# A first feed-forward stage that adds onto a stored residual, with the shared join on TensorE and the reciprocal roots on ScalarE

## The edit

Before the first feed-forward's work, the residual is stored into `ys` (16 DMAs); GpSimd waits for these, and its result scatters then add onto the rows in DRAM. The rows are fetched straight into `h`, and VectorE's addition of them goes. The shared part's TensorE group begins with a product of `h` with the identity, so that the sum stands in PSUM, and ScalarE copies it into `h` instead of VectorE's addition. The reciprocal roots, a power on GpSimd, become Ln and Exp on ScalarE.

```diff
-def fetch_rows(sp, g, ys, b, par):
-    sp.dma_start(g.yg[:, par, :, :], ys[...]).then_inc(g.y_in[par], 16)
+def fetch_rows(sp, g, ys, b):
+    if b > 1:
+        sp.wait_ge(g.y_in[b % 2], 16 * (b // 2))
+    sp.dma_start(h_rows(g, b), ys_rows(ys, b)).then_inc(g.y_in[b % 2], 16)
...
# first feed-forward, SyncE, behind the weight loads
+            for b in range(B):
+                sp.dma_start(ys_rows(ys, b), h_rows(g, b)).then_inc(h_kept, 16)
...
# its result scatters, GpSimd
                 pool.indirect_dma_start(ys[:, :], bass.IndirectOffsetOnAxis(ap=ydest[:, n:n + 1], axis=0),
-                                        yo[:, r, :], None, bounds_check=YROWS - 1, oob_is_err=False).then_inc(y_out[r], 16)
+                                        yo[:, r, :], None, bounds_check=YROWS - 1, oob_is_err=False,
+                                        compute_op=ALU.add).then_inc(y_out[r], 16)
+            pool.wait_ge(h_kept, 16 * B)
...
# second attention, SyncE
-                if not isinstance(k, int) or k + 5 < B:
-                    sp.wait_ge(y_added, k + 4)
-                    fetch_rows(sp, g, ys, k + 5, 1 - s.par)
+                if k + 5 < B:
+                    fetch_rows(sp, g, ys, k + 5)
...
# TensorE
                     for it in range(2):
+                        b = k - 1
+                        pe.matmul(pG[0:HT, D * it:D * it + D], ident[0:HT, 0:HT],
+                                  h[:, D * (2 * b + it):D * (2 * b + it) + D], start=True, stop=False)
                         mm = pe.matmul(pG[0:HT, D * it:D * it + D], a[:, HT * it:HT * it + HT], swd[:, :],
-                                       start=True, stop=True)
+                                       start=False, stop=True)
...
# ScalarE: power(s) stands behind the decay weights and ahead of the silu
+            def power(s):
+                if s.later:
+                    act.wait_ge(eps3, s.k + 4)
+                if s.now:
+                    act.wait_ge(eps4, s.k + 1)
+                other = 2 * ((s.k + 3) % 2)
+                parts = [other] * s.later + [1] * s.now
+                at = slice(min(parts), max(parts) + 1)
+                act.activation(logs[:, at, :], rstd[:, at, :], ACT.Ln).then_inc(log_set, 1)
+                act.wait_ge(log_set, s.k + 4)
+                act.activation(rstd[:, at, :], logs[:, at, :], ACT.Exp, scale=-0.5).then_inc(powered, 1)
...
+                if s.gone:
+                    act.wait_ge(sdn_full, k - 1)
+                    act.copy(h[:, 2 * D * (k - 2):2 * D * (k - 1)], pG[0:HT, :]).then_inc(sh_added, 1)
...
# VectorE
-            def add_shared(s, k):
-                dve.wait_ge(sdn_full, k - 1)
-                dve.tensor_tensor(h_tile(k - 2), pG[0:HT, :], h_tile(k - 2), ALU.add).then_inc(sh_added, 1)
...
-                dve.wait_ge(y_in[1 - s.par], 16 * (s.half + 2 + s.par))
-                dve.tensor_tensor(h_tile(b), h_tile(b), yg[...], ALU.add).then_inc(y_added, 1)
-                statistics(b, 0, y_added, stat3, mv3, eps3)
+                statistics(b, 0, stat3, mv3, eps3)
...
# GpSimd
-                pool.tensor_tensor(at, at, g.mhalf[...], ALU.pow).then_inc(powered, 1)
...
-                    pool.tensor_tensor(scrap[0:1, 6 + s.par:7 + s.par], scrap[0:1, 2:3], scrap[0:1, 3:4], ALU.add)
+                    wait_for(pool, paused, k - 2)
+                    pool.tensor_tensor(scrap[0:1, 6:7], scrap[0:1, 2:3], scrap[0:1, 3:4], ALU.add).then_inc(paused, 1)
                     scatter(s.slot(2), 0)
                     scatter(s.slot(2), 1)
-                if s.later or s.now:
-                    power(s)
```

More of the change, by code:

```diff
@@ L110, in before, with h_rows, ys_rows @@
         return Step(self.i, 0) if self.par else Step(self.i - 1, 1)
-def fetch_rows(sp, g, ys, b, par):
-    sp.dma_start(g.yg[:, par, :, :], ys[bass.ds(b * N + 1, N), :].rearrange("(t p) d -> p t d", t=2)).then_inc(g.y_in[par], 16)
+def h_rows(g, b):
+    return g.h[:, 2 * D * b:2 * D * b + 2 * D].rearrange("p (t d) -> p t d", t=2)
+def ys_rows(ys, b):
+    return ys[b * N + 1:b * N + 1 + N, :].rearrange("(t p) d -> p t d", t=2)
+def fetch_rows(sp, g, ys, b):
+    if b > 1:
+        sp.wait_ge(g.y_in[b % 2], 16 * (b // 2))
+    sp.dma_start(h_rows(g, b), ys_rows(ys, b)).then_inc(g.y_in[b % 2], 16)
 def load_rows1(sp, g, xe, e, r, arrived):
@@ L859, in stage_ffn0 @@
         W_IN = 16 * (2 * E0 + 2)
-        gate_in, w_in = g.gate_in, sem("b_w_in")
+        gate_in, w_in, h_kept = g.gate_in, sem("b_w_in"), sem("b_h_kept")
         ln_stat, ln_mv, ln_eps, ln_pow, ln_done = (sem("b_" + n) for n in ("ln_stat", "ln_mv", "ln_eps", "ln_pow", "ln_done"))
@@ L1177, in _ @@
                 sp.wait_ge(y_out[r], 16 * (TILES0 // RING))
-            fetch_rows(sp, g, ys, 0, 0)
-            fetch_rows(sp, g, ys, 1, 1)
+            fetch_rows(sp, g, ys, 0)
+            fetch_rows(sp, g, ys, 1)
         @block.tensor
@@ L1386, in stage_attention1 @@
             g.wraw, g.graw, g.wd, g.nbd, g.oscale, g.dcst, g.attention1_in)
-        wqk, wvo, gT, yg = g.wqk, g.wvo, g.gT, g.yg
+        wqk, wvo, gT = g.wqk, g.wvo, g.gT
         stats = sb("stats", [HT, 2, 2, 6])
@@ L1390, in stage_attention1 @@
         rstd = sb("rstd", [HT, 3, 2])
+        logs = sb("logs", [HT, 3, 2])
         shift = sb("shift", [HT, 2])
@@ L1432, in stage_attention1 @@
         y_in = g.y_in
-        y_added, stat3, mv3, eps3, norm3, negated, shifted = sems("y_added stat3 mv3 eps3 norm3 negated shifted")
-        powered = sem("c_powered")
+        stat3, mv3, eps3, norm3, shifted = sems("stat3 mv3 eps3 norm3 shifted")
+        powered, log_set, paused = sem("c_powered"), sem("c_log_set"), sem("c_paused")
         t3_full, t3_out, g_full, g_out, v_full, v_out = sems("t3_full t3_out g_full g_out v_full v_out")
@@ L1634, in step @@
                     e.then_inc(wgt_set, 1)
+                if s.later or s.now:
+                    power(s)
                 if s.past:
@@ L1654, in h_tile, with statistics @@
                 return h[:, bass.ds(b * (2 * D) + D * it, D)]
-            def statistics(b, n, added, stat, aggregated, eps):
-                dve.wait_ge(added, b + 1)
+            def statistics(b, n, stat, aggregated, eps):
+                if n:
+                    dve.wait_ge(o_added, b + 1)
+                else:
+                    dve.wait_ge(y_in[b % 2], 16 * (b // 2 + 1))
                 for it in range(2):
@@ L1729, in add_rows @@
                 b = k + 3
-                dve.wait_ge(y_in[1 - s.par], 16 * (s.half + 2 + s.par))
-                dve.tensor_tensor(h_tile(b), h_tile(b), yg[:, 1 - s.par, :, :].rearrange("p t d -> p (t d)"), ALU.add).then_inc(y_added, 1)
-                statistics(b, 0, y_added, stat3, mv3, eps3)
+                statistics(b, 0, stat3, mv3, eps3)
             def decay_gate(s, k):
@@ L1745, in add_retention @@
                                          op0=ALU.mult, op1=ALU.add).then_inc(o_added, 1)
-                statistics(k, 1, o_added, stat4, mv4, eps4)
+                statistics(k, 1, stat4, mv4, eps4)
             def choose(s, k):
@@ L1805, in step @@
                         place(s, k)
-                    add_shared(s, k)
                 if s.past:
@@ L1826, in _ @@
         def _(pool):
[L1827 to L1837, removed]
             def scatter(q, it):
@@ L2163, in audio_tower @@
         g.gT = sb("gT", [128, DC, E1])
-        g.yg = sb("yg", [HT, 2, 2, D])
         stage_ffn0(nc, g, w, xs, ys, xe, acc, out)
```

## The computation

```python
h = tok(x)                                   # (16, 250, 256)
h = h + attn0(layernorm(h))
h = h + ffn0(layernorm(h))                   # one of 8 experts per token
h = h + attn1(layernorm(h))                  # decaying causal weights
h = h + ffn1(layernorm(h))                   # routed (4 of 32) + shared

# ffn0:  y = gelu(x @ W1[e] + b1[e]) @ W2[e] + b2[e],  e = argmax(softmax(x @ Wg + bg))
# shared part of ffn1:  (silu(g) * u) @ shared_w_down,  [g, u] = x @ shared_w_gate_up
# layernorm:  (x - mean) / sqrt(var + 1e-5)
```

## Baseline

| | |
|---|---|
| median of 3 runs | 1255.39 us |
| profiled execution, its own time | 1256.97 us |
| its span | 1255.1 us |
| TensorE busy, share of the span | 1027.9 us, 82% |
| GpSimd busy | 894.2 us, 71% |
| VectorE busy | 793.7 us, 63% |
| ScalarE busy | 637.9 us, 51% |
| first feed-forward's result scatters, first to last start | 730.0 to 816.9 us |
| sequences' shared parts added, first to last start | 863.8 to 1065.0 us |

### Its profile

How to read it: one execution, slowest core, us unless ns; L and a number is a source line. 1 busy time by engine, 2 the same in 40 slices (tenths; PEclk the granted TensorE clock), 3 DMA queues, 4 the chain that set the end, 5 groups by cost and what they waited for, 6 DMA issues and landing times. The chain is left out here.

```text
span 1255.1 us, 25256 instructions
## 1 busy us (share of the span) xinstructions
PE 1027.9 (82%) x6866; PEld 813.5 (65%) x6867; DVE 793.7 (63%) x3430; ACT 637.9 (51%) x1857; POOL 894.2 (71%) x926
## 2 busy tenths in 40 slices
PE   6679999999999999999867599948888885488840
PEld 3457777777777777777656477737776674466630
DVE  4676777777777777777478544437888876143423
ACT  2277777777777777777711133325565553122210
POOL 0788889999988989989437535514787878477870
PEclk9799999999999999999965699969999997699985
DMA  5100111101111112000072333232343211399979
GB/s 177 39 16 18 52 52 52 50 10 40 50 51 50 51 50 90 19 1 2 1 217 71 95 98 107 87 112 60 110 127 96 55 25 21 81 239 236 228 124 396
DMA packets 90589, 108.50 MB, mean 86 GB/s; under 512 B 25680, under 2 KB 76424, under 8 KB 90396
## 3 DMA queue, kind: packets, MB, share of 16 engines
q1 hardware_dynamic: 58380, 81.70, 20.2%
q0 software_dynamic: 31568, 25.51, 10.3%
q10 hardware_dynamic: 576, 0.53, 0.1%
HBM read 59.21 MB, written 57.58 MB: 93 GB/s over the span
## 5 line engine op out<-in xcount | busy, mean ns | idle before, releaser
L532 ACT ACTIVATE pr<-sm,nmax 125x125 f32<-125x125 f32 (+1 forms) x512 | 224.6, 443 | 7.5 <-DVE nmax L678 7.4
L778 POOL TENSOR_TENSOR pr<-pr,rinv 125x250 f32<-125x250 f32 (+1 forms) x256 | 203.1, 815 | 16.8 <-DVE rinv L685 16.8
L766 POOL TENSOR_TENSOR rot<-rot,cst 128x500 f32<-128x500 f32 x128 | 149.3, 1166 | 52.6 <-DVE rot L696 50.7
L1841 POOL DMA_INDIRECT xe<-c_xr,c_rowi x128 | 156.0, 1219 | 40.6 <-issue 37.3
L678 DVE CUSTOM_DVE_ANT_0 sm<-Sp,cst 125x125 f32<-125x125 f32 (+1 forms) x512 | 150.1, 350 | 45.7 <-issue 45.7
L539 ACT COPY prT<-PT 125x750 f32<-125x750 f32 x128 | 100.8, 787 | 127.0 <-PE PT L393 127.0
L393 PEld LDWEIGHTS PT<-cst,pr 125*125 125x125 f32 x768 | 93.9, 189 | 48.9 <-issue 47.8
L393 PE MATMUL PT<-cst,pr 125*125 125x125 f32 x768 | 117.3, 289 | 6.4 <-POOL pr L778 6.2
L384 PE MATMUL Sp<-kT,qT 64*125 64x125 f32 (+1 forms) x1024 | 117.7, 349 | 0.6 <-POOL qT L771 0.3
L422 PE MATMUL Pj<-wo,oT 128*125 128x256 f32 x768 | 101.5, 281 | 1.4 <-DVE oT L663 1.4
L422 PEld LDWEIGHTS Pj<-wo,oT 128*125 128x125 f32 x768 | 97.8, 186 | 5.6 <-DVE oT L663 1.6
(11 more groups left out here) (279 smaller groups left out, 2433.2 us busy)
## 6 DMA issues: line engine op xcount, KB each, us to landing
xe<-wraw SPq DMA_DIRECT2D x16, 530.0 KB, 4.9
ffn_x<-xe SPq DMA_DIRECT2D x32, 265.0 KB, 4.1
ffn_wgu<-in_L_ffn_w_gate_up_dram SPq DMA_DIRECT2D x32, 256.0 KB, 3.7
xin<-in_x_dram SPq DMA_DIRECT2D x16, 500.0 KB, 4.0
b_xg<-xs SPq DMA_DIRECT2D x39, 128.5 KB, 2.1
acc<-wraw SPq DMA_DIRECT2D x9, 512.0 KB, 5.8
b_w<-in_L_ffn_W_dram SPq DMA_DIRECT2D x16, 256.0 KB, 6.2
ffn_wdn<-in_L_ffn_w_down_dram SPq DMA_DIRECT2D x32, 128.0 KB, 4.3
```

The source lines that it names most:

```text
L532: e = act.activation(pr[:, t % 2, hd, c], sm[:, t % 2, hd, c], ACT.Exp, bias=nmax[:, t % 2, it, hd:hd + 1], scale=-1.0, accum_out=sums[:, ...
L766: pool.tensor_tensor(turned, turned, cst[:, C_SIN:C_SIN + N].unsqueeze(1).broadcast_to([128, 2, N]), ALU.mult).then_inc(rot_set, 1)
L778: e = pool.tensor_tensor(part, part, rinv[:, t % 2, :, it:it + 1].broadcast_to([HT, 2, HT * (it + 1)]), ALU.mult)
L1841: pool.indirect_dma_start(xe[:, :], bass.IndirectOffsetOnAxis(ap=rowi[:, q, it, c:c + 1], axis=0), xr[:, q, it, :], None, bounds_check=E * ...
```

## Timing with the edit

About level: a run takes 0.37% less time than it did.

The kernel takes 1249.9 us (median of 20 runs, 1243.32 to 1255.0) where the kernel before takes 1254.14 us (1250.92 to 1259.25). The ratio is 0.9963, 95% interval 0.9948 to 0.9977: faster by 4.2 us (medians) to 4.6 us (ratio), where 9 us were forecast. The profiled execution took 1247.67 us, its span is 1245.7 us.

What follows compares the result with a forecast made beforehand. GpSimd's queue was taken to set the second attention stage's pace. Attention -13 us, pipeline fill +1, tiles +2, last landing +1 and residual stores +1 sum to -9, so 1246 us, 1236 to 1257 in 8 of 10 cases.

Steps and rivals of the forecast that it cites:

- GpSimd sets the pace in the second attention stage, and the root is 1.0 us of it per sequence.: Second attention stage: GpSimd's scatters, gaps and roots fill 186 of 190 us; moving the root frees about 1.0 us per sequence.
- VectorE loses two additions, so it should follow: Second attention stage: VectorE loses two additions per sequence, one at 0.68 us, the other alike, so it should follow.
- some of the gain may stick in ScalarE's queue, 0.85 us x 15 = 13 us off: Second attention stage: ScalarE's new queue order may hold back some gain, so 0.85 us x 15 = 13 us counted.
- TensorE takes the two extra products in time in which it waits: Second attention stage: TensorE gains two products of about 0.40 us each per sequence, in time it now waits for VectorE.
- The accumulating scatter of 1.55 us just fills the tile; 2 us for 39 tiles, 1 us for the last landing.: First feed-forward: 0.56 us more per scatter about fills GpSimd's spare 0.61 us; 2 us for 39 tiles, 1 us landing.
- the way in which these scatters become the pace, with 1264 us: First feed-forward: accumulating scatters set the pace, 16 us more, attention saves only 7 us: 1264 us; slower by over 0.3% 0.14.
- 1 us for storing the residual, as it should hide behind the routing.: Before the first feed-forward: storing the residual adds 1 us, as it should mostly hide behind the routing.
- 1 us lost while the pipeline fills.: Second attention stage: 1 us lost while the pipeline fills, as the root now stands behind the decay weights.

## Review

### Why the direction held and the gain was half of what was forecast

The forecast was 1246 us, 9 us under the kernel before; measured are 1249.9 us against 1254.14 us, a ratio of 0.9963 (0.9948 to 0.9977), 4.6 us. Main cause: the second attention stage's scatters went from 213.8 to 204.8 us, 9.0 us less, because the reciprocal roots left GpSimd's full queue and the shared addition left VectorE's part of a ring of engines that was as long (13.5 us per sequence); storing the residual ahead of the first feed-forward gave 4.9 us of it back.

- *GpSimd sets the pace in the second attention stage, and the root is 1.0 us of it per sequence.* This held, but it was half of the condition. With the roots put back on GpSimd and the rest of the change kept, GpSimd was full again and the stage's scatters took 210.5 us; the time was 1255.63 us (ratio 1.0002), the stores' cost included. With nothing but the roots moved, they took 212.3 us and the kernel 1253.67 us (0.9993): GpSimd then waited 0.8 us per sequence for VectorE's placement. With the roots and the shared addition moved and the first feed-forward left as before the change, they took 202.3 us. Each part alone gives the stage 1.5 to 3.3 us; both together give 9 us and more.
- *VectorE loses two additions, so it should follow; some of the gain may stick in ScalarE's queue, 0.85 us x 15 = 13 us off.* This is the step that failed in size: 0.57 us per sequence came, 9.0 us. VectorE's sum of work was not the limit, its place in a ring was: placement and second norm on VectorE, turn and products up to the first of the scores on TensorE, ScalarE's queue up to the silu, product on VectorE, 12.9 us round. The change took the shared addition (0.68 us) out of this ring and put the roots into it, ahead of the silu, where they hold it up by 0.33 us; another 0.25 us went to copies of the placement (the step that works out each token's rows in the expert buffer), which stood still beside GpSimd's scatters. With the two root activations moved behind the silu both went, the round trip fell to 12.35 us, about what GpSimd's own queue needs, the scatters took 197.6 us and the kernel 1242.56 us (0.9909). The forecast named ScalarE's order as a doubt and priced it at under 0.1 us per sequence; with the copies it was the new limit.
- *TensorE takes the two extra products in time in which it waits.* This held: with them in place the stage still reached 12.45 us per sequence, the pipeline's start included. Their size was misread: "two products of 0.40 us" were four matmuls per sequence (56 in 14 sequences, 15.8 us, before the change), and the extra ones took 19.4 us in 15 sequences, 1.3 us per sequence and not 0.8.
- *The accumulating scatter of 1.55 us just fills the tile; 2 us for 39 tiles, 1 us for the last landing.* The mechanism held, the size was smaller: 87.1 us from first to last scatter where the plain ones took 86.9, and 0.7 us in all up to the last scatter. So the way in which these scatters become the pace, with 1264 us, did not come.
- *1 us for storing the residual, as it should hide behind the routing.* This term was mis-sized: 4.9 us. SyncE issued the last of these 4 MB at 704.6 us; the blocks of zeros that fill up the experts' buffers, which it issued from 708.8 us on, took 7.4 us to issue instead of 5.2 and landed later on both queues that carry them, and the first tile load waits for them. With the stores moved to the end of the first attention stage the routing took 69.7 us as before the change, not 74.4; the time of that kernel (0.9932, 0.9898 to 0.9966) doesn't by itself separate it from the whole change.
- *1 us lost while the pipeline fills.* It went the other way, 1.9 us less in the two profiles; with the first feed-forward as before the change (no stores, plain scatters, rows added by VectorE) it was 46.2 us against 46.4, so this comes with the changed first feed-forward. That it is VectorE's addition, saved by fetching the rows in place, is likely but not shown by itself.

The first part of the change, taken as a whole, costs more than it brings: with the first feed-forward as before and only the join on TensorE and the roots on ScalarE, the kernel took 1243.76 us (0.9917, 0.9896 to 0.9937). Stores of 4.9 us and 2.5 us in the attention stage stand against some 2 us in the fill.

That the total came out within 4 us of the forecast is partly luck: the attention stage and the stores were forecast 4.0 and 3.9 us too favourably, the fill and the 39 tiles 2.9 and 2.3 us too unfavourably.

### What to carry to other kernels

Before counting what a full queue loses as gain, walk the next longest ring around it, operation by operation, and see on which side of it each moved instruction lands: here a stage took 204.8 us with two small activations ahead of the silu and 197.6 us with them behind it. An operation whose mean load falls need not follow; its place between two waits decides. Extra stores "in the shade" of a stage have to be set against that stage's last, dependent transfers: here they cost 4.9 us when issued until 3 us before the last scatter of the routing, and nothing in the routing when issued a stage earlier.

### What the runs showed of the hardware

The copy, tensor-scalar operation and cast of VectorE's placement stood still beside GpSimd's indirect DMAs or did not, depending on how long before the DMA's end they began. One step after the change:

```profile
942.25 1.19 POOL L1860 DMA_INDIRECT xe<-c_xr,c_rowi  x1 [0.30 <-issue]
...
942.84 0.60 DVE L1743 COPY c_xr<-c_pick 125x8 f32<-125x8 f32 x1
942.92 0.53 DVE L1744 TENSOR_SCALAR c_xr<-c_xr 125x2 f32<-125x2 f32 x1
942.99 0.47 DVE L1746 CAST c_rowi<-c_row 125x8 uint32<-125x8 f32 x1
```

and one with the first feed-forward as before:

```profile
940.71 1.19 POOL L1846 DMA_INDIRECT xe<-c_xr,c_rowi  x1 [0.31 <-issue]
...
941.10 0.17 DVE L1727 COPY c_xr<-c_pick 125x8 f32<-125x8 f32 x1
941.17 0.16 DVE L1728 TENSOR_SCALAR c_xr<-c_xr 125x2 f32<-125x2 f32 x1
941.25 0.16 DVE L1730 CAST c_rowi<-c_row 125x8 uint32<-125x8 f32 x1
...
942.61 1.48 POOL L1846 DMA_INDIRECT xe<-c_xr,c_rowi  x1 [0.49 <-issue]
```

In the first, the copy begins 0.60 us before the scatter ends, and it and the two behind it end with the scatter (943.44 to 943.46 us). In the second, it begins 0.80 us before the end and takes 0.17 us. These copies stand in the ring, and with the whole change they were caught in nearly every sequence (mean 0.565 us), with the roots behind the silu rarely (0.191 us). Caught, a round took 12.89 us, and not caught, with the first feed-forward as before, 12.65 us, and of its parts only VectorE's differs (3.55 and 3.30 us): that is where the 2.5 us of the attention stage lie. The last row above goes with it: as long as VectorE still added the rows, one scatter of each sequence took 1.46 to 1.56 us, as at 942.61 beside the row addition, where the others took 1.19 to 1.21, and those behind it came later against the next placement. The last row addition began at 992.9 us and the last such scatter at 993.2; in the placements at 1016.95 and 1029.82 us the copy was caught (0.58 us), and GpSimd waited 0.35 us for each, as with the whole change. No run changed the phase alone, so this is read from the traces and not shown by an experiment.

The Trainium skill, "SBUF — State Buffer", section "Who interferes with whom", says that copy, cast and tensor_scalar can enter modes that take the port pair which VectorE shares with GpSimd, and that whichever issues first holds it for its whole instruction while the other is blocked. The trace agrees for the placement's operations that begin 0.2 to 0.6 us ahead of a scatter's end, which end with it, and differs for those that begin 0.65 us or more ahead of it: they ran their 0.16 to 0.17 us beside it.
